# Attention and routed convolutions: opening by channel halves, end by column halves, router logits of the last image from o

**Profile.** One profiled execution on the slowest core, in us unless ns is written; L12 is line 12 of the kernel. 1 busy time (PEld: TensorE's weight loads), 2 busy tenths in 40 slices (PEclk: granted clock), 3 DMA queues, 4 the chain that ended last, 5 costly groups with the idle time before them and its releaser, 6 DMA issues.

```text
span 234.6 us, 3754 instructions; the slowest of 8 cores (230.8 to 234.6 us)
## 1 busy us (share of the span) xinstructions
PE 220.3 (94%) x1292; PEld 130.5 (56%) x1292; DVE 180.8 (77%) x330; ACT 118.0 (50%) x223; POOL 115.1 (49%) x83
## 2 busy tenths in 40 slices
PE   7899999999996999999999996999999989999880
PEld 7786788637535637778356432565573544373230
DVE  2497998998975952699479980799799995668974
ACT  2186447908716944887076402492392676000734
POOL 5027213899996766999605103288076304500300
PEclk9999999999997999999999997999999999999998
DMA  6690000002001000000212220041121100100044
GB/s 123 185 215 32 0 1 5 0 0 65 0 3 45 3 1 0 1 3 10 57 46 47 77 68 27 0 128 19 43 63 50 45 0 1 48 0 0 1 179 179
DMA packets 8402, 10.38 MB, mean 44 GB/s; under 512 B 2688, under 2 KB 4416, under 8 KB 8384
## 3 DMA queue, kind: packets, MB, share of 16 engines
q1 hardware_dynamic: 8384, 10.15, 15.9%
HBM read 7.96 MB, written 2.13 MB: 43 GB/s over the span
## 4 chain that ended last, share of the span: by engine, by line
PE 65%; POOL 10%; DVE 7%; DMA 6%; issue 5%; ACT 4%; SPq 1%; ACTq 0%; POOLq 0%; DVEq 0%
PE S L965 15%; PE R L758 10%; POOL psum_p L426 7%; PE S L944 6%; PE S L946 4%; PE R L923 4%; DVE mx L1175 4%; PE S L948 4%; PE S L758 4%; PE R L840 3%; DMA xin<-in_x_dram 3%; DMA z_dram<-zc 2%; PE S L893 2%; PE R L893 2%; PE R L833 1%
## 5 line engine op out<-in xcount | busy, mean ns | idle before, releaser
L1175 DVE TENSOR_REDUCE mx<-R 128x1 f32<-128x512 f32 x120 | 73.2, 681 | 7.6 <-PE R L923 7.5
L1035 ACT ACTIVATE prob<-S 128x512 f32<-128x512 f32 x128 | 65.2, 604 | 6.4 <-PE S L952 5.8
L965 PE MATMUL S<-prob,V 128*64 128x512 f32 x256 | 56.9, 595 | 0.0
L946 PE MATMUL S<-q_hi,k_lo 64*128 64x512 f32 x128 | 48.2, 406 | 0.0
L426 POOL TENSOR_TENSOR psum_p<-psum_p,prob 128x1024 f32<-128x1024 f32 x18 | 45.0, 2501 | 1.2
L923 PE MATMUL R<-k_hi,q_hi 64*128 64x512 f32 x120 | 42.1, 412 | 0.0
L944 PE MATMUL S<-q_hi,kd_hi 64*128 64x512 f32 x96 | 39.2, 433 | 0.0
L965 PEld LDWEIGHTS S<-prob,V 128*64 128x64 f32 x256 | 18.2, 137 | 33.9 <-issue 32.9
L948 PE MATMUL S<-q_lo,kd_hi 64*128 64x512 f32 x96 | 35.9, 397 | 0.0
L426 POOL TENSOR_TENSOR psum_p<-prob 128x1024 f32<-128x1024 f32 x8 | 19.2, 2404 | 21.4 <-ACT prob L1035 21.4
L657 POOL TENSOR_TENSOR o<-o,rz 128x512 f32<-128x512 f32 x7 | 10.5, 1497 | 34.0 <-DMA rz<-z_dram 34.0
(11 more groups left out here) (201 smaller groups left out, 370.4 us busy)
## 6 DMA issues: line engine op xcount, KB each, us to landing
ex_early<-in_experts_dram SPq DMA_DIRECT2D x6, 352.0 KB, 3.6
rz<-z_dram SPq DMA_DIRECT2D x14, 128.0 KB, 3.1
out_dram<-prob SPq DMA_DIRECT2D x6, 256.0 KB, 2.2
xin<-in_x_dram SPq DMA_DIRECT2D x4, 256.0 KB, 5.1
x<-in_x_dram SPq DMA_DIRECT2D x4, 256.0 KB, 6.6
V<-in_experts_dram SPq DMA_DIRECT2D x2, 352.0 KB, 3.4
prob<-in_wqkv_dram SPq DMA_DIRECT2D x4, 128.0 KB, 4.5
zc<-zrow SPq DMA_DIRECT2D x28, 1.0 KB, 1.7
```

The costliest lines, as they stand in the source:

```text
L946: last = nc.tensor.matmul(s_bank(g, kt, a), k_lo[own(a), p, keys], q_hi[own(a), p, px(hf)], start=False, stop=False, skip_group_check=True)
L965: last = nc.tensor.matmul(pv_bank(BLOCKS * i + b)[own(a), :], V[:, i, b // NH, kt, a * D:a * D + D], prob[:, s % PBUF, a, :], start=(kt == ...
L1035: nc.scalar.activation(prob[:, s % PBUF, a, :], s_bank(BLOCKS * i + s // KT, s % KT, a), ACT.Exp, scale=D ** -0.5).then_inc(exp_done, 1)
L1175: nc.vector.reduce_max(mx[:, g % 2, nh, QT * a + q:QT * a + q + 1], place(("fill", 0, number)), AX.X).then_inc(max_read, 1)
```

**Old kernel.**

| what | value |
|---|---|
| median of 3 timed runs | 235.22 us (234.75 to 236.99) |
| the profiled execution, its own time | 236.58 us |
| its span on the slowest core (6) | 234.6 us |
| spans of the 8 cores | 230.8 to 234.6 us |
| PE busy | 220.3 us (94%) |
| DVE busy | 180.8 us (77%) |
| ACT, POOL busy | 118.0 us (50%), 115.1 us (49%) |
| chain that ended last, by engine | PE 65%, POOL 10%, DVE 7%, DMA 6%, issue 5%, ACT 4% |

**Computes.**

```python
def reference(x, ...):                              # x: 16 x 256 x 32 x 32, float32
    # layer 0: group norm (32 groups), attention of 4 heads over 1024 positions
    xn = group_norm(x, gn_w, gn_b)
    qkv = einsum('oc,bchw->bohw', qkv_w, xn) + qkv_b
    q, k, v = split(qkv); attn = softmax(q k / sqrt(64)); o = attn v
    x = x + einsum('oc,bchw->bohw', proj_w, o) + proj_b
    # layer 1: 8 experts mixed for each image, then three convolutions
    pooled = x.mean(axis=(2, 3))
    rw = sigmoid(pooled @ router_w.T + router_b)    # 8 gates for each image
    w1, w2, w3 = (sum over e of rw[e] * experts[e])
    h = relu(bn1(conv1x1(x, w1)))                   # 256 -> 64
    h = relu(bn2(conv3x3(h, w2)))                   # 64 -> 64
    return relu(bn3(conv1x1(h, w3)) + x)            # 64 -> 256
```

**Patch.** In the opening, the group statistics of image 0 are averaged and turned into scale and offset for channel half 0 first and for half 1 behind it, in two rounds of two small matmuls in place of one round. The 24 matmuls of the first four results (k and q of both column halves) no longer run result by result: FIRST orders them so that eight products of channel half 0 come first, in four banks at once. GpSimd makes the scale of half 0; gavg and the vectors are loaded by ScalarE's queue.

At the end of image 1, a new weight wrp = (projection weights) x (router weights), made early by the job "comp" from a second copy of the projection weights, is multiplied by the sums of o, and the result is added in PSUM to the router product of x, of the bias and of the router bias. The job "osum", its additions and the logit addition on VectorE are gone; ScalarE takes the exponential straight from PSUM. The 3x3 convolution, the third product, the last sums and the stores of image 1 run in column halves of 256, so there are eight results and eight stores in place of four results. The second-pair k and q of image 0 are kept in plain copies, and their low parts and some of the scale preparation move from the prologue into the steps. All tables of side jobs and the sharing of the key sums between VectorE and GpSimd (DVE_TILES, MERGE) are ordered anew.

```diff
+WARM = (13, 1, 6, 1, 0)
+
+FIRST = [(term, 0, f) for term in range(2) for f in range(4)] + [(0, 1, 0), (0, 1, 1), (1, 1, 0), (1, 1, 1), (2, 0, 0), (2, 0, 1), (0, 1, 2), (0, 1, 3),
+         (1, 1, 2), (1, 1, 3), (2, 1, 0), (2, 1, 1), (2, 0, 2), (2, 0, 3), (2, 1, 2), (2, 1, 3)]
...
+        def turn_of(i, f):
+
+            return f if i == 0 else CC
+
+        def channels(i, f):
+
+            return slice(f, f + 1) if i == 0 else slice(0, CC)
...
+        def columns(i, n):
+
+            return slice(HALF // 2 * n, HALF // 2 * n + HALF // 2) if i == B - 1 else slice(0, HALF)
+
+        def results(i):
+            return 8 if i == B - 1 else 4
...
-            inverse_deviation(0)
+            pool.wait_ge(norm_loaded, 16)
+            inverse_deviation(0, 0)
+            affine(pool, nc.gpsimd, 0, 0)
+            inverse_deviation(0, 1)
...
+            def first_product(term, c, f):
+
+                hf, isq = f // 2, f % 2
+                if c == 0 and term == 0:
+                    pe.wait_ge(w_hi_ready, 1)
+                    pe.wait_ge(x1_high if hf else x0_high, 1)
+                elif term == 1:
+                    pe.wait_ge(dve_set, 1)
+                elif term == 2:
+                    pe.wait_ge(xsplit_ready if hf else x0_split, c + 1)
+                if c == 1 and term < 2:
+                    if hf:
+                        pe.wait_ge(x1_high, CC)
+                    else:
+                        pe.wait_ge(x0_high_by_dve, 1)
+                w, m = ((w_hi, x_hi), (w_lo, x_hi), (w_hi, x_lo))[term]
+                at = C * (1 - isq)
+                last = nc.tensor.matmul(place(("qk", 0, f)), w[:, c, at:at + P], m[:, c, px(hf)], start=(c, term) == (0, 0), stop=(c, term) == (1, 2),
+                                        skip_group_check=True)
+                if (c, term) == (1, 2):
+                    last.then_inc(filled["qk"], 1)
...
-                    pe.wait_ge(pooled, i + 1)
+                    pe.wait_ge(rest_loaded, 16 * 2)
+                    pe.wait_ge(consts_set, CONSTS_SET)
+                    if i == B - 1:
+                        pe.wait_ge(base_ready, 1)
+                    else:
+                        pe.wait_ge(pooled, i + 1)
+                    sums = pool_base if i == B - 1 else pool2
                     for c in range(CC):
-                        last = nc.tensor.matmul(bank[:, 0:E], pool2[:, c:c + 1].to_broadcast([P, P]), wr[:, c, :], start=(c == 0), stop=(c == CC - 1))
-                elif kind == "osum":
-                    pe.wait_ge(osum_ready, BLOCKS - 1)
-                    pe.wait_ge(o_last_norm, 2)
-                    for oc in range(CC):
-                        for c in range(CC):
-                            last = nc.tensor.matmul(bank[:, 3 * oc:3 * oc + 3], wp[:, c, oc * P:oc * P + P], osum[:, c, :],
-                                                    start=(c == 0), stop=(c == CC - 1))
+                        nc.tensor.matmul(bank[:, 0:E], sums[:, c:c + 1].to_broadcast([P, P]), wr[:, c, :], start=(c == 0), stop=False)
+                    last = nc.tensor.matmul(bank[:, 0:E], share[:, 0:1].to_broadcast([P, P]), rbias[:, :], start=False, stop=(i < B - 1))
+                    if i == B - 1:
+                        pe.wait_ge(read["comp"], 1)
+                        pe.wait_ge(osum_ready, BLOCKS - 1)
+                        for c, n in ((0, 0), (0, 1), (1, 0)):
+                            nc.tensor.matmul(bank[:, 0:E], osum[:, c, n:n + 1].to_broadcast([P, P]), wrp[:, c, :], start=False, stop=False)
+                        return
+                elif kind == "comp":
+                    pe.wait_ge(rest_loaded, 16 * 2)
+                    pe.wait_ge(rows_of_wp_loaded, 16)
+                    for c in range(CC):
+                        for oc in range(CC):
+                            last = nc.tensor.matmul(bank[:, c * E:c * E + E], wp_rows[:, oc, c * P:c * P + P], wr[:, oc, :], start=(oc == 0), stop=(oc == CC - 1))
...
+            def tap(i, turn):
+
+                n, k = divmod(turn, TAPS)
+                bank, part = place(("conv2", i, n)), columns(i, n)
+                if k == 0 and tenant_before["conv2", i, n]:
...
-                    last = nc.tensor.matmul(bank[own(hf), :], mixed[:, i, M1 + k * WID:M1 + k * WID + WID], src,
+                    last = nc.tensor.matmul(bank[own(hf), part], mixed[:, i, M1 + k * WID:M1 + k * WID + WID], src,
                                             start=(k == 0), stop=(k == TAPS - 1))
...
+            def last_logits():
+
+                bank = place(("router", B - 1, 0))
+                for n in range(2):
+                    pe.wait_ge(o_last_norm, n + 1)
+                    last = nc.tensor.matmul(bank[:, 0:E], osum[:, PAIRS - 1, 1 + n:2 + n].to_broadcast([P, P]), wrp[:, PAIRS - 1, :], start=False, stop=(n == 1))
+                last.then_inc(filled["router"], 1)
...
-            job("gna", 0, 0, [], place(("gna", 0, 0)))
-            warm_up(WARM[1])
-            job("gnb", 0, 0, [], place(("gnb", 0, 0)))
-            warm_up(WARM[2])
+            for c in range(CC):
+                job("gna", 0, c, [], place(("gna", 0, c)))
+                warm_up(WARM[2 * c + 1])
+                job("gnb", 0, c, [], place(("gnb", 0, c)))
+                warm_up(WARM[2 * c + 2])
+            for f in range(4):
+                for tenant in [tenant_before["qk", 0, f]]:
+                    if tenant:
+                        released(*tenant)
+            for term, c, f in FIRST:
+                first_product(term, c, f)
...
-                    act.wait_ge(read["router"], i + 1)
+                    act.wait_ge(filled["router"], i + 1)
                     wait(act, rw_ready, i)
-                    nc.scalar.activation(rexp[:, :], logit[:, :], ACT.Exp, scale=-1.0).then_inc(rexp_ready, 1)
+                    nc.scalar.activation(rexp[:, :], bank[:, 0:E], ACT.Exp, scale=-1.0 / N).then_inc(read["router"], 1)
+                elif kind == "comp":
+                    act.wait_ge(filled["comp"], 1)
+                    nc.scalar.activation(wrp[:, :, :], bank[:, 0:CC * E].rearrange("p (c e) -> p c e", c=CC), ACT.Copy).then_inc(read["comp"], 1)
...
+            nc.scalar.dma_start(gavg[:, :], group_avg).then_inc(gavg_loaded, 16)
+            nc.scalar.dma_start(vec[:, :], vecs).then_inc(norm_loaded, 16)
+            act.wait_ge(aff, 3)
+            high_part(0, 0, x0_high)
             act.wait_ge(w_first_loaded, 32)
             nc.scalar.activation(w_part(w_hi[:, :, :], W_FIRST), w_part(w_stage, W_FIRST), ACT.Copy).then_inc(w_hi_ready, 1)
-            act.wait_ge(aff, 3)
-            nc.scalar.activation(x_hi[:, 0, px(0)], xs[0][:, 0, px(0)], ACT.Identity, bias=gbi[:, 0:1], scale=gsc[:, 0:1]).then_inc(x0_high, 1)
-            nc.scalar.activation(x_norm[:, 1, px(0)], xs[0][:, 1, px(0)], ACT.Identity, bias=gbi[:, 1:2], scale=gsc[:, 1:2]).then_inc(x0_norm_by_act, 1)
-            for c in range(CC):
-                nc.scalar.activation(x_hi[:, c, px(1)], xs[0][:, c, px(1)], ACT.Identity, bias=gbi[:, c:c + 1], scale=gsc[:, c:c + 1]).then_inc(x1_high, 1)
+            high_part(0, 1, x1_high)
+            norm_by_act(0, 0)
+            norm_by_act(0, 1)
...
-                elif kind == "osum":
-                    nc.vector.reduce_sum(pool_o[:, :], bank[:, 0:3 * CC].rearrange("p (c k) -> p c k", k=3), AX.X).then_inc(read["osum"], 1)
-                    dve.wait_ge(read["osum"], 1)
-                    dve.wait_ge(base_ready, 1)
-                    dve.wait_ge(filled["router"], B - 1)
-                    nc.vector.tensor_tensor(pool2[:, :], pool_o[:, :], pool_base[:, :], ALU.add).then_inc(pooled, 1)
-                elif kind == "router":
-                    wait(dve, rexp_ready, i)
-                    nc.vector.scalar_tensor_tensor(out=logit[:, :], in0=bank[:, 0:E], scalar=1.0 / N, in1=rbias[:, :],
-                                                   op0=ALU.mult, op1=ALU.add).then_inc(read["router"], 1)
...
-                    for part in parts_of(i, f):
-                        nc.vector.scalar_tensor_tensor(out=result(i, f)[:, part], in0=bank[:, part], scalar=bn_s[:, 2 + oc:3 + oc],
-                                                       in1=xs[i][:, oc, px(hf)][:, part], op0=ALU.mult, op1=ALU.add).then_inc(read["conv3"], 1)
...
-            job("gna", 0, 0, place(("gna", 0, 0)))
-            dve.wait_ge(consts_set, 6)
-            deviations(dve, nc.vector, 0)
-            job("gnb", 0, 0, place(("gnb", 0, 0)))
-            dve.wait_ge(norm_loaded, 16)
-            variance(dve, nc.vector, 0)
-            affine(dve, nc.vector, 0)
-            dve.wait_ge(aff, 3)
-            nc.vector.tensor_scalar(x_hi[:, 1, px(0)], xs[0][:, 1, px(0)], gsc[:, 1:2], gbi[:, 1:2], ALU.mult, ALU.add).then_inc(x0_high_by_dve, 1)
+                job("gna", 0, c, place(("gna", 0, c)))
+                if c == 0:
+                    dve.wait_ge(consts_set, 6)
+                deviations(dve, nc.vector, 0, c)
```

(63 more changed lines are left out.)

310 lines of the change are left out of this document (174 added, 136 removed), and 16 rows, old and new, of tables (ACT_WORK, SIDE).

**Effect.** The kernel now needs 1.4% less time.

The changed kernel takes 231.36 us, the median of 4 runs (230.56 to 231.84). Its ratio to the kernel before is 0.9857, 95% interval 0.9822 to 0.9891: 1.4% or 3.4 us faster (the two medians by themselves, 235.22 and 231.36 us, lie 3.9 us apart). In a second session it came out at 0.9854 (0.9792 to 0.9916), with medians of 234.32 and 231.19 us. Three executions of all sessions (252.52 and 237.28 us of the kernel before, 236.20 us of the run with one round of statistics) were in a slower state of the chip and are left out of the medians and ratios.

The account below looks back on a forecast made before the run. The prediction took chains to bound the opening and the end, and TensorE the long middle. From 235.2 us it took 1.1 (opening), 2.0 (gates) and 1.2 (column halves), giving 230.9 us, range 228.9 to 233.6.

Parts of the forecast that it names:

- the opening by channel halves: Opening: eight of the first 24 matmuls run ahead of the second half's chain; 1.3 us off there, 1.1 us at the end.
- the early gates: End of image 1: gate values come 3.3 us earlier through a shorter path, of which 2.0 us comes off the time.
- the column halves at the end: End, behind the taps: work on half as many columns brings the first store, and so the end, 1.2 us earlier.
- the reading of the middle as full: Long middle: TensorE busy at 90% or more almost everywhere, so no gain was counted there.
- the way to a slower time: Middle: new orders open 0.1 us waits in each of 64 steps, 6.4 us, giving 237.3 us; slower by over 1%: 0.05.

**Why the forecast time was right and its sum was not.**

**The total.** Forecast were 230.9 us, from 228.9 to 233.6, and faster by over 1% with 0.82. Measured were 231.36 us, by the ratio 3.4 us or 1.4% faster. The forecast took off 4.3 us in three terms: the opening by channel halves, the early gates, and the column halves at the end. The three together measured about 1.9 us; the other 1.5 us came from a source that the sum did not hold. The total was near because two errors met. That is luck.

**Main cause, first part: the middle, not forecast.** The middle is the stretch from the first exponential to the last product of probabilities with V of image 1. The change also reorders every list of side jobs and moves the low parts of image 0's second pair of k and q into it. In the old trace TensorE stood still there for 1.82 to 1.88 us near 71 us on every core, 0.5 to 2.1 us near 141 us and 0.8 to 1.3 us near 188 us. In the new one nothing over 0.64 us is left, and the middle went from 162.1 to 159.2 us. With the opening, the column halves and the early gates all taken back, the kernel took 232.28 us, still 0.9934 of the time before, so this part alone is worth 1.5 us. That is after what the new logit path costs, some 0.5 us at the end and 1.06 us of TensorE in the middle for the product that makes wrp.

The step that failed is the reading of the middle as full, from digits of 9 in slices of 5.9 us. The same row of the page had the standstills in it: the two 6s, at 70 to 76 and at 141 to 147 us, and the 8 at 188 to 194 us, are these three. The forecast said "almost everywhere" and put the exceptions at nothing; in them TensorE was idle for 4.4 us on the median core, as much as the whole sum. It used the middle only as the way to a slower time.

The worth of one such standstill was tried by itself. In the old kernel ScalarE normalised image 1 before it copied o out of the PSUM bank that TensorE wanted; with these two jobs exchanged, and nothing else, the old kernel took 0.9937 of its time, 1.5 us less. The other two standstills were not tried one by one.

**The middle's orders are no gain by themselves.** Put alone into the old kernel they gave 1.004, slower. GpSimd was free to add at the moment when VectorE made its four key sums in a row, three of these took 7.87 us in place of 3.74 us, and TensorE stood still for 2.1 us. In the changed kernel GpSimd happens to wait 5.3 us there, for a low part of the second pair. With that one job of GpSimd moved one place later, the changed kernel took 238.3 us, 1.0182 of the time before: 7 us lost. The place of this one job, which came out of the prologue, is thus a condition of the middle's gain. How much of the gain each order brings is open.

**Second part: the gates.** The forecast had the gates 3.3 us earlier, and they are 3.4 us earlier. It said that VectorE works nearly without a break from the gates on, so that 2.0 us come through. They do not: the last mixed weights come 0.2 us earlier than before (23.22 us behind the last product with V in place of 23.39). With the gates put back to their old place alone they come at 23.89 us, and the kernel took 232.3 us in place of 231.2, ratio 0.9913 against 0.9854. So the early gates bring 0.7 us at the last weights (1.1 to 1.4 us of time, on an end that spreads by 1.5 us from core to core), and 0.5 us is lost again against the kernel before. The step that failed is the overlap with TensorE's fixed work. The forecast counted the old sum's 0.95 us and the router's product as gone, but the router's product is still there, and eight narrow matmuls (2.3 us in the trace) stand where the two took 1.46 us. The first convolution starts 13.74 us after the last product with V, 13.54 us before, and VectorE, which got its gates early, waits 1.30 us for TensorE's projections.

**Third part: the opening, 1.1 us forecast, 0.5 to 0.7 us measured.** With the statistics in one round again, and with the longer warm-up that goes with it, the first exponential came 1.0 to 1.6 us later, but the kernel took 231.65 us in place of 231.19 (0.7 us by the ratios). The mechanism was right: eight products of channel half 0 run ahead of the second half's chain. What the forecast put at nothing is the clock. With the new opening the granted clock is at the lower of its two levels for 3.4 us near the first products on four of eight cores; there TensorE's work from the first product to the first exponential takes 25.1 us in place of 23.8 us on three of them. With one round it is at 1.00 there on all eight cores. The median core gained 1.5 us, the slowest, which sets the time, 0.7 us. One reading was wrong too: the rows ending at 19.29 us were 18 products, not 24, since the old order made the fourth result later, between the first scores. The length of one is then 0.27 us and eight take 2.1 us, not 1.6.

**The column halves, 1.2 us forecast, 0.3 us measured.** With whole column tiles at the end the kernel took 231.46 us in place of 231.19, ratio 0.9865 against 0.9854, a difference inside the intervals. The first store does go 1.3 us earlier with halves, as forecast. The term failed in what follows: the last store is issued 28.4 us after the last product with V in both kernels, before and after. The last result is ready 4.67 us behind the last weights, 5.25 with whole tiles (4.90 in the kernel before), and then it waits 0.55 us for SyncE, where eight issues of about 0.45 us stand end to end. The forecast put only the bytes (1 MB at 219 GB/s, 4.8 us) behind the first store, which now took 5.8 us, and did not count the issues.

**The way to a slower time** was half real. The new orders can open waits in the middle, and did so in two experiments, at 1.004 and 1.018, but as one standstill of 2.1 or 3.7 us and not as 0.1 us in each step. In the changed kernel it did not happen.

**What to carry to other kernels.**

Before saying that a stretch has nothing to give, look at each digit under 9 in the bounding engine's row and list its idle gaps one by one, with who ended each: two 6s and an 8 in a row of 9s stood for 4.4 us here. In a hand-ordered schedule look at queues that serve two masters, as ScalarE's did here, where one job that waits for a slow engine holds back a short one that frees a bank; exchanging two entries gave 1.5 us. And cutting the last outputs finer pays only as long as the queue that issues the stores keeps up: count issues times their length, next to bytes. And where the slowest core sets the time, look at the granted clock core by core: an opening that gave the median core 1.5 us gave the slowest 0.7 us.

**What was not expected of the hardware.**

**Additions on VectorE and on GpSimd do not run side by side.** A VectorE addition of two 128x1024 tensors in SBUF takes 1.22 us alone and up to 3.35 us while GpSimd adds, whose own takes 2.37 to 2.40 us. The 3.35 us one began 0.10 us after GpSimd's and ended 1.08 us after it, nearly its own time again. Four in a row went from 5.0 to 10.1 us. It also goes the other way: in the old kernel, beside VectorE's additions, GpSimd's three small steps towards the scale and offset of image 1 took 1.17, 1.70 and 0.66 us, and 0.57, 0.71 and 0.19 us in the changed one, where VectorE makes no key sums at that time. These are a part of the wait behind the standstill at 71 us. The Trainium skill, page "SBUF — State Buffer", section "Who interferes with whom", says that a VectorE instruction with two inputs in SBUF contends with a GpSimd instruction that reads SBUF, and calls the ports that they share an exclusive lock. The traces agree with both. VectorE's max over a PSUM bank kept its 0.68 us in every run.

**A short standstill can cost its length twice.** The granted clock can fall behind it. In the old kernel, after the 1.8 us near 71 us, it read 0.82 to 0.94 from 70 to 74 us and 0.76 to 0.84 from 74 to 80 us on five of the eight cores, and stayed at 1.00 on the other three; with the standstill at 0.93 us it stayed at 1.00 there on all eight, and behind the 3.7 us of the slowed additions it fell on all eight. Core 6 of the old kernel:

```profile
70.00:74.00 4.00, 2.17 (x16) 1.52 (x13) 1.51 (x3) 3.08 (x5) 3.85 (x2) 0.82 0.27 66
74.00:80.00 6.00, 6.00 (x46) 4.79 (x42) 5.26 (x9) 5.06 (x11) 2.58 (x2) 0.84 0.01 3
```

That is 0.18 x 4 + 0.16 x 6 = 1.7 us of TensorE at full speed, on top of the standstill. Since the metric is the slowest core, it is enough that one core meets it.
